# Reordering stage one of a conditioning and mixture-of-experts kernel: centred second weights, variance on ScalarE, grouped statistics, weight merges four steps later

## The edit

Everything is in stage one and routing; stage two is the same code. In short:

- The merges run four halves behind the blocks (`BEHIND = 4`): two of them before block 1, six in each of blocks 1 to 6, eight in block 7's stretch and two after the last block's routing.
- The columns of `int_W2` and the row `b2` are centred once on chip, so layer two gives centred rows; ScalarE squares them from PSUM and sums (`variance`), and VectorE no longer takes their moments.
- Moments of `x` are taken in groups of blocks (1, 2, 2, 3) and not block by block.
- The three small networks are computed turned (values along the partitions), with their sums by matmuls with ones.
- The one-hot columns of the first 12 tiles are made by VectorE in the last block and no longer by GpSimd after it.
- Gathered table rows have two buffers; some loads and the engines' preambles are put in another order.

```diff
+NSTEP = E * HALVES
+BEHIND = 4
 # DMA queue
-            sp.dma_start(net, a.net)...
             sp.dma_start(int_w1, ...)
-            sp.dma_start(net_rows[0:NBATCH, :], a.net_rows.partition_broadcast(NBATCH))...
+            sp.dma_start(net, a.net)...
...
             for e in range(1, E):
+                if e > 1:
+                    store_rows(e - 2)
                 load_weights(e, (0,))
                 load_lora(e, slice(0, LK13), 4)
                 load_weights(e, (1,))
-                if e > 1:
-                    store_rows(e - 2)
 # ScalarE
+            def variance(b):
+                act.wait_ge(S.l2_ps, b + 1)
+                ...
+                for k in range(KB):
+                    act.activation(u[:, k, :], ps_l2[:, k, 0:D], ACT.Square, accum_out=c_ss[:, k:k + 1]).then_inc(S.c_ss, 1)
 # GpSimd
-            rstd_c(NB - 1)
-            pool.wait_ge(S.place, 8)
-            columns_early(0, K * EARLY // 2)
             u_low(NB - 1)
-            columns_early(K * EARLY // 2, K * EARLY)
+            low_part(NSTEP - 2)
+            low_part(NSTEP - 1)
 # VectorE
-            def stats_c(b): ...      # bn_stats of ps_l2, x2
-            def moments_c(b): ...    # bn_aggr, x2
-            def center_c(b): ...     # (ps_l2 - mean) * g, x2
-            def finish_u(b): ...     # c_sb * rstd + be, x2 of 256
+            def scale_c(b):
+                for k in range(KB):
+                    dve.scalar_tensor_tensor(u[:, k, :], ps_l2[:, k, 0:D], c_rs[:, k:k + 1], norm_rows[:, 0, :],
+                                             mul, mul).then_inc(S.chat, 1)
+            def finish_u(b):
+                dve.wait_ge(S.chat, (b + 1) * KB)
+                dve.tensor_tensor(u, u, norm_rows[:, 1:2, :].to_broadcast([P, KB, D]), add).then_inc(S.u, 1)
+            def center_w2():         # once: 3 bn_stats, 3 bn_aggr, 3 subtractions
             def block_of(b):
+                n = b * HALVES - BEHIND
+                scale_h(b + 1)
+                stats_h(b + 1)
+                merge(n)
+                moments_h(b + 1)
                 raw_logits(b - 1)
-                center_c(b - 1)
-                merge(b, 1)
                 logits(b - 1)
+                merge(n + 1)
+                scale_c(b - 1)
+                shift_h(b + 1)
+                merge(n + 2)
                 finish_u(b - 1)
                 sort_logits(b - 1)
                 find_experts(b - 1)
+                merge(n + 3)
+                products_x(b + 1)
+                merge(n + 4)
+                products_h(b + 1)
+                merge(n + 5)
             # last block: choose, positions(early) as before, then
+            merge(n + 4)
+            columns(0, 8)
+            merge(n + 5)
+            columns(8, 16)
+            merge(n + 6)
+            columns(16, K * EARLY)
+            merge(n + 7)
             raw_logits(b)
-            center_c(b)
             logits(b)
             sort_logits(b)
             find_experts(b)
             choose(late, NB, 2)
+            scale_c(b)
             finish_u(b)
+            merge(NSTEP - 2)
+            merge(NSTEP - 1)
 # TensorE
-            lora(0, 0)
-            layer2(0)
-            for h in range(1, HALVES):
-                lora(0, h)
+            lora(0)
+            transpose_h(1)
+            layer2(0)
+            gains_h(1)
+            lora(1)
             def block_of(b):
-                layer1(b, 0, lambda: lora(b, 0))
-                lora(b, 1)
+                n = b * HALVES - BEHIND
+                layer1(b, 0, lambda: lora(n))
+                lora(n + 1)
                 if not last:
                     transpose_x(b + 1)
+                layer1(b, 1, lambda: lora(n + 2))
+                lora(n + 3)
+                if not last:
                     transpose_h(b + 1)
                     gains_ts(b + 1)
-                layer1(b, 1, lambda: lora(b, 2))
-                lora(b, 3)
+                lora(n + 4)
+                layer2(b)
                 if not last:
                     gains_h(b + 1)
-                layer2(b)
-                lora(b, 4)
-                lora(b, 5)
+                lora(n + 5)
```

More of the change, by code:

```diff
@@ L118, in build @@
         hhT = part(DC * BT)
-        pw_rows = part(KB * 2 * D).rearrange("p (k n) -> p k n", k=KB)
+        pw_rows = [part(KB * 2 * D).rearrange("p (k n) -> p k n", k=KB) for _ in range(2)]
         xT_at = at[0]
@@ L150, in build @@
         lora_k = part(LORA // 2, F16)
[L151 to L161, removed]
+        h_st, h_mv = part(KB * 6), part(KB * 2).rearrange("p (k n) -> p k n", k=KB)
+        x_mv = part(TILES * 2).rearrange("p (j n) -> p j n", n=2)
+        x_ve, x_rs, x_nm = part(TILES), part(TILES), part(TILES)
+        h_ve, h_rs, h_nm = part(KB), part(KB), part(KB)
+        c_ss, c_ve, c_rs = part(KB), part(KB), part(KB)
+        w_st, w_mv = part(18), part(6).rearrange("p (k n) -> p k n", k=3)
+        v_ve, v_rs = part(3 * NBATCH), part(3 * NBATCH)
+        minus_half, eps_sb = part(TILES), part(TILES)
+        aw_e, aw_m, aw_s, aw_r, mixw = part(6), part(1), part(1), part(1), part(6)
+        row16, row16_f = part(2, I32), part(1)
         lg_in = part(KB * E).rearrange("p (k e) -> p k e", k=KB)
         lg_sb = part(KB * E).rearrange("p (k e) -> p k e", k=KB)
-        x_nm, h_nm = part(KB), part(KB)
         path_ids = part(TILES, I32)
@@ L185, in build @@
         mlp_w1 = net[:, NET_W1:NET_W2].rearrange("p (k n) -> p k n", k=3)
-        mlp_w2 = net[:, NET_W2:].rearrange("p (k c n) -> p k c n", k=3, c=DC)
+        mlp_b2, mlp_g, mlp_be = (net[:, NET_ROWS + n * 3 * DC:NET_ROWS + (n + 1) * 3 * DC]
+                                 for n in range(3))
+        mlp_w2 = net[:, NET_W2:NET_ROWS].rearrange("p (k c n) -> p k c n", k=3, c=DC)
         shift_Z = wl[:, NET:NET + DC * NKIND * ROWS].rearrange("p (c k r) -> p c k r", c=DC, k=NKIND)
@@ L189, in build @@
         mlp_h = net_small[:, 0:12].rearrange("p (k c b) -> p k c b", k=3, c=DC)
[L190 to L196, removed]
+        mlp_v = net_small[:, 12:24].rearrange("p (c n) -> p c n", c=DC)
+        mlp_sq = net_small[:, 24:36].rearrange("p (c n) -> p c n", c=DC)
         lora_f = w_lo[:, 3 * WE:3 * WE + 2 * LORA].bitcast(F32)
@@ L431, in rstd, with rstd_x @@
                 pool.tensor_tensor(rs, ve, minus_half[0:rs.shape[0], 0:rs.shape[1]], ALU.pow).then_inc(done, 1)
-            def rstd_x(b):
-                rstd(x_mv[:, :, 1], x_ve, x_rs, S.x_mv, (b + 1) * KB, S.x_rstd)
+            def rstd_x(first, end):
+                j = slice(first * KB, end * KB)
+                rstd(x_mv[:, j, 1], x_ve[:, j], x_rs[:, j], S.x_mv, end * KB, S.x_rstd)
             def rstd_h(b):
@@ L481, in _, with lora_low @@
[L481 to L485, removed]
+            def lora_low(n):
+                part_ = slice(n * LORA // 4, (n + 1) * LORA // 4)
+                pool.wait_ge(S.lora_hi, n // 2 + 1)
+                pool.tensor_tensor(lora_l[:, part_], lora_f[:, part_], lora_h[:, part_], ALU.subtract).then_inc(S.lora_lo, 1)
@@ L486, in _ @@
+            rstd_h(0)
+            rstd_x(1, 3)
+            lora_low(0)
+            lora_low(1)
+            lora_low(2)
+            pool.wait_ge(S.v, 6)
+            pool.tensor_tensor(v_rs, v_ve, minus_half[:, 0:3 * NBATCH], ALU.pow).then_inc(S.v_rstd, 1)
+            lora_low(3)
+            gather_path(2)
             rstd_h(1)
[L487 to L490, removed]
+            gather_path(3)
@@ L506, in block_of @@
+                if b + 1 < NB:
+                    rstd_h(b + 1)
+                low_part(n)
+                low_part(n + 1)
                 if b + 3 < NB:
                     gather_path(b + 3)
[L508 to L515, removed]
@@ L517, in _ @@
-            for b in range(NB):
+                low_part(n + 2)
+                if b == 1:
+                    rstd_x(5, NB)
+                u_low(b - 1)
+                low_part(n + 3)
+                low_part(n + 4)
+            rstd_x(3, 5)
+            low_part(0)
+            for b in range(1, NB):
                 block_of(b)
+            for n in range(NB * HALVES - BEHIND - 1, NSTEP - 2):
+                low_part(n)
+            rstd_c(NB - 1)
             pool.wait_ge(S.picked, 1)
@@ L659, in _ @@
                     act.activation(dst, src, ACT.Identity, bias=int_b1[:, c:c + 1]).then_inc(S.bias_blk, 1)
+            copy_xT(1)
+            act.wait_ge(S.bias_blk, DC * NBATCH)
+            hidden(0)
             act.wait_ge(S.v_ps, 1)
             act.copy(int_w2v[:, :, D:], ps_n[:, 2 * D - DC * E:].rearrange("p (c e) -> p c e", c=DC)).then_inc(S.w2v, 1)
-            copy_xT(1)
             hhat(1)
             copy_hT(1)
+            high_part(0)
+            xhat(2)
             def block_of(b):
-                last = b == NB - 1
-                if b:
-                    high_part(b, 0)
-                if b and not last:
-                    copy_xT(b + 1)
-                    copy_hT(b + 1)
-                if b:
```

(131 more changed lines are left out.)

357 lines of the change are left out of this document (145 added, 212 removed).

## The computation

```python
def _mlp_ln(s, W1, b1, W2, b2, g, b):
    return _ln(silu(s @ W1 + b1) @ W2 + b2, g, b)

h = _ln(x, pw_g[pathway_ids], pw_b[pathway_ids])          # 250 table rows
h = _ln(h, cp_g[compartment_ids], cp_b[compartment_ids])  # 5 table rows
t = _ln(x, tm_g[time_steps], tm_b[time_steps])
m, n, r = (x + _mlp_ln(state_k, ...)[:, None, :] for k in (mem, noi, res))  # once per batch
s = _ln(x, ms_g[scale_type], ms_b[scale_type])
w = softmax(aw)
u = _mlp_ln(concat([w[0]*h, w[1]*t, w[2]*m, w[3]*n, w[4]*r, w[5]*s]), int_W1, ..., int_g, int_be)

gates = top-2 of softmax(u @ Wg.T), renormalized
h1 = u @ (W1[e] + B1[e] A1[e]).T + b1[e]
h3 = u @ (W3[e] + B3[e] A3[e]).T + b3[e]
y_e = (silu(h1) * h3) @ (W2[e] + B2[e] A2[e]).T + b2[e]
out = x + sum over the two chosen experts of gate * y_e
```

## Baseline

| what | value |
| --- | --- |
| runs, median (lowest to highest) | 406.12 us (398.86 to 409.15) |
| profiled execution, its own time | 395.36 us |
| its span in the profile | 393.6 us |
| PE busy in the span | 320.0 us (81%) |
| DVE busy | 262.6 us (67%) |
| POOL busy | 231.0 us (59%) |
| ACT busy | 143.8 us (37%) |
| granted TensorE clock, mean | 0.916 of full |
| merges (L848) | x48, 685 ns each, 34.2 us idle before them |
| matmul, busy, from 0 to 60 us by 10 us | 6.7, 7.1, 5.8, 9.1, 6.5, 6.4 us |
| the same, 60 to 120 us | 4.5, 8.0, 7.3, 9.4, 7.0, 8.4 us |
| granted clock, 30 to 80 us by 10 us | 0.83, 0.71, 0.67, 0.50, 0.59 |

### Profiler output for the unedited kernel

The page is one execution under the profiler, slowest core; times in us unless marked ns, Lnnn a source line. Parts: engine busy times, 40 slices in busy tenths (PEclk is TensorE's granted clock), DMA queues, the critical chain, the costliest instruction groups (busy, mean ns, idle before and its releaser), DMA issues. The chain is left out here.

```text
span 393.6 us, 6334 instructions
## 1 busy us (share of the span) xinstructions
PE 320.0 (81%) x1704; PEld 197.8 (50%) x1705; DVE 262.6 (67%) x608; ACT 143.8 (37%) x267; POOL 231.0 (59%) x251
## 2 busy tenths in 40 slices
PE   6758665679697797988758989999999998999960
PEld 3427532446374464655316445555565554656540
DVE  2777355378788879668672567777786766768740
ACT  2533233146254444433220134443443443444420
POOL 4541726458677585655895405767765575756352
PEclk9998765599899999999865899999999999999995
DMA  7992664956345363549301677999999999989762
GB/s 227 365 364 91 206 226 145 424 182 241 107 157 160 109 205 78 184 134 424 162 27 32 143 126 135 145 177 177 173 166 160 148 145 161 180 143 161 114 102 27
DMA packets 82038, 67.20 MB, mean 171 GB/s; under 512 B 65562, under 2 KB 73770, under 8 KB 81194
## 3 DMA queue, kind: packets, MB, share of 16 engines
q1 hardware_dynamic: 72332, 49.72, 49.5%
q0 software_dynamic: 8768, 14.42, 19.8%
q10 hardware_dynamic: 912, 2.77, 2.1%
HBM read 42.36 MB, written 12.12 MB: 138 GB/s over the span
## 5 line engine op out<-in xcount | busy, mean ns | idle before, releaser
L1524 PE MATMUL bank<-w_hi,region 128*128 x312 | 99.9, 383 | 6.8 <-issue 5.1
L550 POOL DMA_INDIRECT out_rows<-region x39 | 62.1, 1592 | 55.7 <-ACT region L717 27.9
L445 POOL TENSOR_TENSOR w_lo<-region,w_hi 128x512 f16<-128x512 f32 x48 | 52.8, 1108 | 24.2 <-ACT w_hi L600 23.9
L1524 PE MATMUL bank<-w_lo,region 128*128 x156 | 59.8, 383 | 0.0
L848 DVE SCALAR_TENSOR_TENSOR region<-region,bank 128x512 f32<-128x512 f32 x48 | 32.9, 685 | 34.2 <-PE bank L1298 20.9
L703 ACT ACTIVATE region<-region 128x512 f32<-128x512 f32 x39 | 24.6, 630 | 76.2 <-DVE region L1202 76.2
L531 POOL DMA_INDIRECT region<-u_rows,region x39 | 40.9, 1048 | 19.3 <-issue 13.5
L1524 PEld LDWEIGHTS bank<-w_hi,region 128*128 128x128 f16 x312 | 30.8, 99 | 42.3 <-issue 10.9
L1321 PE MATMUL bank<-region 128*128 128x256 f32 x192 | 51.1, 406 | 0.0
L600 ACT CAST w_hi<-region 128x512 f16<-128x512 f32 x48 | 29.5, 617 | 50.5 <-DVE region L848 50.5
L1321 PEld LDWEIGHTS bank<-region 128*128 128x128 f32 x192 | 36.3, 201 | 9.5 <-issue 3.6
(11 more groups left out here) (194 smaller groups left out, 549.2 us busy)
## 6 DMA issues: line engine op xcount, KB each, us to landing
region<-in_W1T SPq DMA_DIRECT2D x8, 512.0 KB, 3.6
region<-in_W3T SPq DMA_DIRECT2D x8, 512.0 KB, 4.7
region<-in_W2T SPq DMA_DIRECT2D x8, 512.0 KB, 5.2
region<-in_biases SPq DMA_DIRECT2D x1, 3840.0 KB, 13.3
u_rows<-region SPq DMA_DIRECT2D x8, 256.0 KB, 4.4
region<-in_int_W SPq DMA_DIRECT2D x2, 768.0 KB, 15.4
region<-in_xT SPq DMA_DIRECT2D x1, 1536.0 KB, 7.0
region<-in_x_tok SPq DMA_DIRECT2D x1, 1280.0 KB, 6.2
```

The source lines that it names most:

```text
L445: pool.tensor_tensor(w_lo[:, e * WE + h * HALF:e * WE + (h + 1) * HALF], w_full[h % 3], w_hi[:, e * WE + h * HALF:e * WE + (h + 1) * HALF] ...
L550: pool.indirect_dma_start(out, bass.IndirectOffsetOnAxis(ap=slot_rows[:, 1, i:i + 1], axis=0), y_gated[i % 2], None, compute_op=ALU.add).t ...
L1524: last = pe.matmul(bank_[:, :], rowsT[q][:, (part_ + c) * P:(part_ + c + 1) * P], w_[:, ds(at + (w + c * H), H)], start=(n == 0), stop=(n ...
```

## On the chip

Change in run time: -5.7%.

The kernel after the change takes 377.13 us (median; 373.54 to 377.67 us) against 403.1 us before it in the runs of the comparison. The ratio is 0.943, with a 95% interval of 0.935 to 0.951: faster by 5.7%. Some executions of a kernel take a slower course, and the ratios and intervals leave these out, so a ratio is not always the quotient of the two medians beside it.

The account below looks back on a forecast made before the run. Up to about 188 us it took no engine as the bound, but the hand-overs between TensorE and VectorE. Terms of 11 + 8 + 4 = 23 us off 406, less some 2 us given back, made 385 us, range 374 to 398 us.

Parts of the forecast that it names:

- The lag: Preamble and block 1: two merges ahead of block 1 and expert 1's factors needed later put the first block 11 us earlier.
- The steady blocks: Blocks 1 to 6: about 2 us less VectorE work a block saves 1.3 us each, 8 us in all.
- The last block: Block 7: gains nothing, with two more merges and 24 one-hot columns on VectorE at 0.18 us each.
- Routing: Before the slot matmuls: columns made earlier end the 6.06 us wait for GpSimd, less two merges of 0.69 us: 4 us.
- The strongest way to the other side: Preamble: TensorE waits for factors and the networks' exchange, merge waits move into blocks; about 409 us, no separate chance given.
- What stage two gives back: Unchanged stage two: may give back some 2 us through a lower granted clock, 0.93 there before the change.

## Review

### Why the prediction was right, and where its steps were not

The forecast was 385 us with a range of 374 to 398 us, faster; measured were 377.13 us against 403.1 us. The direction and the range held. The forecast took 23 us off in three terms and gave 2 us back; in the profiles the same three stretches are 14.3 and 10.6 us shorter and 1.7 us longer, 23.2 us together. That this is the 23 us forecast is luck: the terms were 11, 8 and 4 us, and their errors cancel. Of the 26 us between the medians the stretches explain these 23.

**Main cause.** The largest part of the gain is that TensorE stopped waiting for VectorE in the steady blocks. There is one PSUM bank for the low-rank product, so TensorE, in program order, stops at the next product until the merge of the last is done. In three blocks of the kernel before, the 200 matmuls took 42.2 of 52.0 us. The other 9.8 us were waits: 4.1 us for the merge behind the longest run of other work on VectorE (merge starts 5.6 us apart at 112.55 and 118.15 us, 6.4 in the block behind), 2.3 us between two low-rank products that stood side by side in TensorE's program, and 3.4 us for VectorE's products ahead of the gain matmuls. After the change, with VectorE's other work spread between the merges (at most 2.7 us from one to the next) and TensorE's program reordered, the 200 matmuls fill 41.04 of 41.04 us, and six blocks take 87.6 us instead of 98.3. The kernel with the merges not delayed is as fast as the whole change (376.95 us), and there the six blocks give 13.0 us, the way to layer two of block 1 gives 6.5 us, and the routing 4.4 us.

That the place of VectorE's work counts more than its amount was shown by two runs with the same instructions. With the moments of layer two and of `x` put back on VectorE side by side ahead of a block's first merge, two merges were 5.5 us apart, TensorE waited 2.32 us, the six blocks took 100.1 us and the kernel 0.979 of the time before. With the moments of `x` in a later gap they were 4.0 us apart, the wait was 0.81 us, the six blocks took 92.4 us (3.8 of it with a wait of 4.32 us for the stored factors and what followed) and the kernel 0.948 of the time before. With the moments of layer two alone they were 3.6 us apart, the wait was 0.48 us, and the six blocks took 0.8 us more than after the change (379.45 us). In all three the wait is the pause less 3.2 us. These runs put back about half of the work that VectorE lost. No run put back TensorE's order alone, so its share, up to 5.7 of the 9.8 us, is read from the rows and not shown by a run.

The rest of the gain lies in the preamble and block 1, 14.3 us net to layer two of block 1 in the trace after. With the merges not delayed that point was still 6.5 us earlier than before (79.07 against 85.61 us); this part comes from the rest of the change, and no run parts it further.

**The lag (11 us forecast for the preamble).** I said that leaving two merges ahead of block 1 instead of six, and needing the stored factors later, puts the blocks 11 us ahead. Layer two of block 1 does come 14.3 us earlier. But the four halves that move have to be done somewhere, and I priced that too low. With the lag alone in the kernel before, block 1's stretch fell from 34.2 to 22.3 us and the kernel's ratio was 0.993 (0.989 to 0.997), less than 1%. With the lag undone in the new kernel, block 1 took 8.5 us more, the steady blocks 2.4 us less, the routing 6.1 us less, and the kernel 376.95 us, not to be told from 377.13. The lag gives next to nothing in the whole; the step that failed is the one that counted its gain at the start and only 1.4 us of price at the end.

**The steady blocks (8 us forecast, 10.6 measured).** The size was near, the reason was wrong. I turned 2 us less work on VectorE into 1.3 us in each block. The blocks gained 1.3, 1.2, 3.5, 3.5, 1.2 and -0.1 us. The 3.5 us are all of TensorE's waits in such a block (17.2 us, with 13.65 of matmuls). The first two gained less, by a wait of 2.10 us for the stored factors and slow matmuls behind it, and the fifth because it took only 14.9 us before. The 1.0 us for the moments of layer two, half of the work that I counted, is worth 0.8 us over all six blocks.

**The last block (no gain forecast).** To its layer two it took 14.08 us against 13.96. The 24 one-hot columns stand behind that, in the routing stretch, and took VectorE 6.85 us, 0.29 us each and not the 0.18 that I took from the eight after the block.

**Routing (4 us saved forecast, 1.7 lost).** The columns' move paid as I reasoned, and the late merges hid it. With the columns back on GpSimd the stretch to the slot matmuls was 29.6 us against 26.2; with them on VectorE and the lag undone it was 20.1 us, against 24.5 before the change. So the columns' move saves 3 to 4 us and the lag's late merges cost 6: columns and merges alternate ahead of the last block's logits.

**The strongest way to the other side** was that the networks' exchange with VectorE holds up TensorE in the preamble. It did, a little: the bias matmuls waited 4.97 us for VectorE and took 5.28 us instead of 2.74, and layer two of block 0 is 2.2 us later than before.

**What stage two gives back (2 us forecast)** can't be read: the stretch varied by 11 us between the profiles of this study with the same code. Its mean granted clock was 0.95 in the profile before and in the one after, so the lower clock that I gave as the reason did not show.

### What to carry to other kernels

Where two engines hand a single buffer back and forth beside their own work, look for the longest run of other work between two hand-overs, not for the busy share: 0.97 us of instructions cost 1.8 or 3.5 us a block where they lengthened it, and almost nothing in a gap a few instructions later. Look in the other engine's program too: two hand-overs side by side cost a wait of 0.78 us in every block here. When work is delayed to get a stall out of the way, look at once for the place where it lands; here it was worth 8.5 us at the start and cost 6.1 us at the end and 2.4 us between. Add up the errors of the terms as well as the terms: here a sum came out right from three that were each 3 to 6 us off. A rival by load needs a run that keeps the load and moves it.

### What the runs showed of the hardware

- One wait of TensorE is paid once, and another of the same length more than once. In the kernel with all moments back on VectorE, TensorE stood 2.32 or 2.33 us once in each of the first five of the six blocks. Of two such waits in a row, the first had four matmuls of 128x256 in 1.03 us behind it, and the block took 16.07 us, 2.32 of them the wait; the second had them in 1.91 us behind it, and the block took 17.74 us:

```profile
124.07 0.39 PE L1312 MATMUL bank<-region 48*128 48x512 f16 x1 [2.32 <-DVE region L845]
...
124.88 1.03 PE L1324 MATMUL bank<-region 128*128 128x256 f32 x4
...
140.14 0.39 PE L1312 MATMUL bank<-region 48*128 48x512 f16 x1 [2.32 <-DVE region L845]
...
141.07 1.91 PE L1324 MATMUL bank<-region 128*128 128x256 f32 x4
```

  The windows view of the second block in three parts:

```profile
130.70:140.10 9.40, 7.12 (x32) 4.83 (x31) 8.14 (x20) 2.06 (x4) 5.79 (x7) 1.00 0.56 176
140.10:144.50 4.40, 4.36 (x14) 3.10 (x14) 2.23 (x9) 3.70 (x7) 3.04 (x4) 0.61 0.46 147
144.50:148.40 3.90, 3.90 (x22) 2.53 (x21) 2.80 (x10) 2.10 (x5) 1.15 (x2) 1.00 0.06 19
```

  The granted clock is full before and after, and 0.61 on average in the 4.4 us behind the stall, so for most of them it is the lower of the two levels, 1.2 GHz. Four matmuls of 128x256 took 1.91 us there and 1.03 us at 2.4 GHz. So the second wait cost 1.7 us more than the first. In the kernel after the change a wait of 2.33 us (ahead of 71.03 us) had full-speed matmuls behind it (1.16 us for four of layer two), and one of 2.10 us (ahead of 86.86 us) slow ones (2.13 us), with a granted clock of 0.82 over the next block. In the kernel before, 9.8 us of waits of at most 1.6 us each within 52.0 us left it at 0.98. Which waits are paid more than once no run here settles. After the change, with TensorE always busy, three blocks in a row have a granted clock of 1.00. The Trainium skill says, in TensorE: Matmul & The Clock Gate, under What's actually happening, that "the default state is throttled, and activity releases the throttle"; by that, the trace agrees.

- VectorE and GpSimd slow each other when both read two operands. The addition of the table rows (128x512, f32) took 0.69 us alone and 1.46 us where it started during a low part on GpSimd (at 137.25 us, the low part running from 136.63 us). Where it started first (122.05 us in the kernel after), the low part took 1.55 us and not 1.09. The low part at 136.63 us took 1.53 us, and had itself begun during another such addition (136.52 to 137.21 us). Each time the one that came second paid some 0.4 to 0.8 us. No run isolated this. The Trainium skill names, in VectorE: DVE Perf Modes, under Two Vector instructions with no wait between them, a "second SBUF read interface, shared with GpSimd"; that fits these rows.
